# Paired heads on separate blocks of TensorE and a new order of a turn in a gated delta rule layer

### What does this kernel compute?

```python
def step(S, xs):
    q_t, k_t, v_t, g_t, beta_t = xs
    S = S * jnp.exp(g_t)[..., None, None]
    pred = jnp.einsum('bhk,bhkv->bhv', k_t, S)
    delta = (v_t - pred) * beta_t[..., None]
    S = S + jnp.einsum('bhk,bhv->bhkv', k_t, delta)
    o_t = jnp.einsum('bhk,bhkv->bhv', q_t, S)
    return (S, o_t)
...
qkvz = hidden_states @ W_qkvz
q, k, v, z = jnp.split(qkvz, ...)
mixed = _causal_conv_silu(jnp.concatenate([q, k, v], axis=-1), conv_weight)
beta = jax.nn.sigmoid(b_gate)
g = -jnp.exp(A_log) * jax.nn.softplus(a + dt_bias)
o = _gated_delta_rule(q, k, v, g, beta)      # q, k l2-normed
x = o * jax.nn.silu(zg)
x = x * jax.lax.rsqrt(var + EPS) * (1.0 + norm_weight)
return x.reshape(b_, t_, VALUE_DIM) @ W_out
# then layernorm, cross attention over 128 memory tokens, layernorm, feed-forward, layernorm
```

### What was edited?

- The two sequences of a step are laid out differently: sequence 1 has its four 32-row quarters in reverse order (`in_rows`, `eyes`, the silu of keys and values, the beta projection, the scores). Its system is then triangular the other way round, and each merge of it covers the opposite block of the array from that of sequence 0 (`STEP32`, `STEP64`). The products of a pair are issued alternately.
- Not shown in the diff below: the eye in both orders (`eyes`), the smaller tiles X32 and X64, the beta projection of sequence 1 by quarters, `turn_out` for one sequence at a time.
- The side matrices X32 and X64 hold a pair of units side by side on different partitions, so they have half the columns; copies into U are one for each sequence and block.
- The 16-wide product writes bank 3 (`x16_bank`) where it wrote the bank that it shared with the later products, and is issued at the end of the turn before.
- The value transposes and the right sides are two halves, `values(f, h)` and `right_side(f, h)`, put at separate places; the transposes of the output likewise.
- The order of the pieces of a turn is new on TensorE, ScalarE and VectorE.

```diff
@@ -209,9 +210,38 @@
 
             return mat[:, at:at + HB * n].rearrange("p (h n) -> p h n", n=n)
 
+        def pairs(mat, n):
+
+            return mat[:, 0:G * n].rearrange("p (g n) -> p g n", n=n)
+
+        def of_seq(mat, b):
+
+            return mat.rearrange("p (g b) t -> p b g t", b=NB)[:, b]
+
+        def in_rows(cols, b):
+
+            return cols if b == 0 else cols.rearrange("p (q t) -> p q t", t=Q)[:, ::-1, :]
+
+        def quarter(q):
+
+            return slice(q * Q, (q + 1) * Q)
+
+        STEP32 = ((0, 0, 1), (0, 2, 3), (1, 3, 2), (1, 1, 0))
+        TOP, LOW = slice(0, 2 * Q), slice(2 * Q, T)
+        STEP64 = ((0, TOP, LOW), (1, LOW, TOP))
+
+
+        def at_col(q):
+
+            return q % 2 * Q
+
         def out_bank(c, n):
 
             return bank[(2 - 2 * n) if c.it == STEPS - 2 else 6 + n]
+
+        def x16_bank(b):
+
+            return bank[1 if b.it == STEPS - 1 else 3]
 
         def x_bank(b):
 
...
@@ -510,15 +545,14 @@
                     last = nc.tensor.transpose(bank[6][:, cols], mixed[:, 1, cols], ident[:])
                 last.then_inc(qt_done, 1)
 
-            def values(f):
-
-                pe.wait_ge(silu_done, NCONV * f.it + 4)
-                for h, read in ((0, at_done), (1, mt_done)):
-                    pe.wait_ge(read, f.it + 1)
-                    for kb in range(G):
-                        cols = slice(kb * T, (kb + 1) * T)
-                        last = nc.tensor.transpose(bank[2 + h][:, cols], mixed[:, 2 + h, cols], ident[:])
-                    last.then_inc(vt_done, 1)
+            def values(f, h):
+
+                pe.wait_ge(silu_done, NCONV * f.it + 3 + h)
+                pe.wait_ge((at_done, mt_done)[h], f.it + 1)
+                for kb in range(G):
+                    cols = slice(kb * T, (kb + 1) * T)
+                    last = nc.tensor.transpose(bank[2 + h][:, cols], mixed[:, 2 + h, cols], ident[:])
+                last.then_inc(vt_done, 1)
 
             def x16(b):
 
...
@@ -526,12 +560,12 @@
                 pe.wait_ge(at_done, b.it + 1)
                 if b.it == STEPS - 1:
                     pe.wait_ge(z_done, 2 * STEPS)
-                elif b.it >= 1:
-                    pe.wait_ge(xg_done, 2 * b.it)
+                else:
+                    pe.wait_ge(rhs_done, 2 * b.it + 2)
                 for i in range(HB):
                     for q in range(NQ):
                         rows = slice(q * Q, (q + 1) * Q)
-                        last = nc.tensor.matmul(x_bank(b)[rows, i * BASE:(i + 1) * BASE], AT[b.par][rows, i, rows], T16[rows, i, 0:BASE],
+                        last = nc.tensor.matmul(x16_bank(b)[rows, i * BASE:(i + 1) * BASE], AT[b.par][rows, i, rows], T16[rows, i, 0:BASE],
                                                 start=True, stop=True)
                 last.then_inc(x_done, 1)
 
...
@@ -552,43 +586,46 @@
             def x32(b):
 
                 pe.wait_ge(t0_set, b.it + 1)
-                for i in range(HB):
-                    for q in (0, 2):
-                        rows, low = slice(q * Q, (q + 1) * Q), slice((q + 1) * Q, (q + 2) * Q)
-                        last = nc.tensor.matmul(x_bank(b)[low, i * Q:(i + 1) * Q], AT[b.par][rows, i, low], T64[rows, i, 0:Q],
+                if 1 <= b.it < STEPS - 1:
+                    pe.wait_ge(xg_done, 2 * b.it)
+                for g in range(G):
+                    for seq, q, l in STEP32:
+                        rows, low, i = quarter(q), quarter(l), g * NB + seq
+                        last = nc.tensor.matmul(x_bank(b)[low, g * Q:(g + 1) * Q], AT[b.par][rows, i, low],
+                                                T64[rows, i, at_col(q):at_col(q) + Q], start=True, stop=True)
+                last.then_inc(x_done, 1)
+
+            def merge32(b):
+
+                pe.wait_ge(u0_set, b.it + 1)
+                pe.wait_ge(xm_done, XM * b.it + 2)
+                for g in range(G):
+                    for seq, q, l in STEP32:
+                        rows, low, i = quarter(q), quarter(l), g * NB + seq
+                        last = nc.tensor.matmul(bank[7][rows, g * Q:(g + 1) * Q], X32[low, g, :], U[b.par][low, i, low],
+                                                start=True, stop=True)
+                last.then_inc(u_done, 1)
+
+            def x64(b):
+
+                pe.wait_ge(t1_set, b.it + 1)
+                for g in range(G):
+                    for seq, rows, low in STEP64:
+                        i = g * NB + seq
+                        last = nc.tensor.matmul(x_bank(b)[low, g * 2 * Q:(g + 1) * 2 * Q], AT[b.par][rows, i, low], T64[rows, i, :],
                                                 start=True, stop=True)
                 last.then_inc(x_done, 1)
 
-            def merge32(b):
-
+            def merge64(b):
+
+                pe.wait_ge(xm_done, XM * b.it + 3)
+                pe.wait_ge(u1_set, b.it + 1)
                 if 1 <= b.it < STEPS - 1:
                     pe.wait_ge(xgt_copied, 2 * b.it)
-                pe.wait_ge(u0_set, b.it + 1)
-                pe.wait_ge(xm_done, XM * b.it + 2)
-                for i in range(HB):
-                    for q in (0, 2):
-                        rows, low = slice(q * Q, (q + 1) * Q), slice((q + 1) * Q, (q + 2) * Q)
-                        last = nc.tensor.matmul(bank[7][rows, i * Q:(i + 1) * Q], X32[low, i, :], U[b.par][low, i, low],
+                for g in range(G):
+                    for seq, rows, low in STEP64:
+                        last = nc.tensor.matmul(bank[7][rows, g * 2 * Q:(g + 1) * 2 * Q], X64[low, g, :], U[b.par][low, g * NB + seq, low],
                                                 start=True, stop=True)
-                last.then_inc(u_done, 1)
-
-            TOP, LOW = slice(0, 2 * Q), slice(2 * Q, T)
-
-            def x64(b):
-
-                pe.wait_ge(t1_set, b.it + 1)
-                for i in range(HB):
-                    last = nc.tensor.matmul(x_bank(b)[LOW, i * 2 * Q:(i + 1) * 2 * Q], AT[b.par][TOP, i, LOW], T64[TOP, i, :],
-                                            start=True, stop=True)
-                last.then_inc(x_done, 1)
-
-            def merge64(b):
-
-                pe.wait_ge(xm_done, XM * b.it + 3)
-                pe.wait_ge(u1_set, b.it + 1)
-                for i in range(HB):
-                    last = nc.tensor.matmul(bank[7][TOP, i * 2 * Q:(i + 1) * 2 * Q], X64[LOW, i, :], U[b.par][LOW, i, LOW],
-                                            start=True, stop=True)
                 last.then_inc(u_done, 1)
 
             def solve(b):
...
@@ -702,50 +739,56 @@
                 if f is None and b is not None:
                     drain(b, c)
                     return
-                if b is not None:
-                    x16(b)
+                if f is not None and f.it == 0:
+                    gram(f, 1)
                 if f is not None:
-                    if f.it > 0:
-                        gram(f, 0)
-                    gram(f, 1)
+                    turn_queries(f)
+                    project(f, 3)
                 if b is not None:
                     merge16(b)
                 if f is not None:
-                    turn_queries(f)
-                    project(f, 3)
                     project(f, 4)
+                if f is not None and f.it > 0:
+                    gram(f, 1)
                 if b is not None:
                     x32(b)
-                if c is not None:
-                    turn_out(f, b, c)
-                    out_proj(c, 0)
-                if c is not None and c.it != STEPS - 3:
-                    out_proj(c, 1)
-                if b is not None:
-                    merge32(b)
-                if c is not None and c.it == STEPS - 3:
-                    out_proj(c, 1)
-                if f is not None and f.it == SUMMED:
-                    sum_over_partitions()
+                if f is not None and f.it > 0:
+                    values(f, 0)
                 if a is not None:
                     project(a, 0)
                 if b is not None:
+                    merge32(b)
+                if a is not None:
+                    project(a, 1)
+                if f is not None and f.it == 0:
+                    values(f, 0)
+                if a is not None and a.it == 0:
+                    spread_decays()
+                    gram(a, 0)
+                if c is not None:
+                    turn_out(f, b, c, 0)
+                if b is not None:
                     x64(b)
-                if f is not None and f.it == 0:
-                    project(a, 1)
+                if b is not None and c is None:
+                    pe.wait_ge(qsq_done, f.it + 1)
+                    keep_busy(16, 6)
+                if c is not None:
+                    turn_out(f, b, c, 1)
+                    out_proj(c, 0)
+                if f is not None and f.it == SUMMED:
+                    sum_over_partitions()
+                if c is not None:
```

(177 more changed lines are left out.)

95 lines of the change are left out of this document (52 added, 43 removed).

### Where does the old version spend its time?

How to read it: one execution, slowest core, us unless ns; L and a number is a source line. 1 busy time by engine, 2 the same in 40 slices (tenths; PEclk the granted TensorE clock), 3 DMA queues, 4 the chain that set the end, 5 groups by cost and what they waited for, 6 DMA issues and landing times. The chain is left out here.

```text
span 308.5 us, 8547 instructions; the slowest of 8 cores (302.1 to 308.5 us)
## 1 busy us (share of the span) xinstructions
PE 276.4 (90%) x3112; PEld 224.4 (73%) x3112; DVE 228.1 (74%) x805; ACT 187.1 (61%) x519; POOL 159.8 (52%) x364
## 2 busy tenths in 40 slices
PE   7795888799999999999998999999998598998882
PEld 6685676589768777886896688778866487887761
DVE  0389778866997898889789968997898338524783
ACT  1441393856777676779578766966775518363533
POOL 7036772878097838756773977287657700000000
PEclk9798999959999999999999999999999979999997
DMA  6338004800445072317404330711001000000001
GB/s 150 114 65 279 5 1 99 246 2 0 110 164 165 3 243 85 111 23 255 163 1 147 131 108 0 243 62 44 2 0 48 24 4 3 0 0 2 0 2 34
DMA packets 20137, 24.20 MB, mean 78 GB/s; under 512 B 1696, under 2 KB 15680, under 8 KB 20096
## 3 DMA queue, kind: packets, MB, share of 16 engines
q1 hardware_dynamic: 19504, 23.47, 24.4%
q10 hardware_dynamic: 592, 0.20, 0.3%
HBM read 23.36 MB, written 0.29 MB: 77 GB/s over the span
## 5 line engine op out<-in xcount | busy, mean ns | idle before, releaser
L1034 DVE SCALAR_TENSOR_TENSOR conv<-bank,taps_w,conv 128x254 f32<-128x254 f32 (+2 forms) x192 | 76.8, 468 | 7.8 <-ACT conv L797 7.6
L455 PE MATMUL bank<-xT,w_in 128*128 128x256 f32 x256 | 65.4, 402 | 2.8 <-issue 1.1
L455 PEld LDWEIGHTS bank<-xT,w_in 128*128 128x128 f32 x256 | 48.8, 201 | 10.6 <-issue 4.0
L373 POOL TENSOR_TENSOR own<-AT,half_of 32x256 f32<-32x256 f32 x32 | 28.5, 890 | 47.2 <-issue 39.3
L397 POOL TENSOR_TENSOR inv<-inv,prod 128x120 f32<-128x120 f32 (+14 forms) x120 | 46.3, 386 | 9.4
L394 POOL TENSOR_TENSOR prod<-rowb,inv 128x120 f32<-128x120 f32 (+14 forms) x120 | 38.7, 322 | 17.1 <-POOL inv L397 0.4
L797 ACT ACTIVATE conv<-bank,taps_w 128x256 f32<-128x256 f32 x62 | 25.8, 467 | 19.1 <-PE bank L455 19.1
L640 PE MATMUL bank<-wo,xgT 128*128 128x256 f32 x128 | 30.2, 386 | 2.8 <-ACT xgT L867 2.8
L460 PE MATMUL bank<-w_in,xT 128*128 128x512 f32 x64 | 30.2, 594 | 0.0
L640 PEld LDWEIGHTS bank<-wo,xgT 128*128 128x128 f32 x128 | 23.5, 190 | 7.4 <-ACT xgT L867 4.5
L810 ACT ACTIVATE mixed<-conv 128x512 f32<-128x512 f32 x32 | 20.0, 626 | 8.6 <-DVE conv L1034 8.0
(11 more groups left out here) (200 smaller groups left out, 531.4 us busy)
## 6 DMA issues: line engine op xcount, KB each, us to landing
w_in<-L_attn_W_qkvz SPq DMA_DIRECT2D x16, 512.0 KB, 7.3
w_in<-L_attn_W_qkvz SPq DMA_DIRECT2D x16, 256.0 KB, 5.2
wo<-L_attn_W_out SPq DMA_DIRECT2D x8, 512.0 KB, 4.2
egb<-eg_scratch SPq DMA_DIRECT2D x14, 256.0 KB, 7.6
w2s<-L_ffn_w SPq DMA_DIRECT2D x1, 704.0 KB, 5.6
w1s<-L_ffn_w SPq DMA_DIRECT2D x1, 640.0 KB, 5.4
w3s<-L_ffn_w SPq DMA_DIRECT2D x1, 640.0 KB, 4.9
x_sb<-x SPq DMA_DIRECT2D x1, 256.0 KB, 3.4
```

What stands on the lines that cost most here:

```text
L373: last = pool.tensor_tensor(own[rows].rearrange("p h n t -> p h (n t)"), AT[f.par][rows, :, rows], half_of[rows].rearrange("p (a n) t -> p ...
L455: last = nc.tensor.matmul(bank[j % 2][:, i * TOK:(i + 1) * TOK], w_in[f.par][:, k, tile_of(j, i), :], xT[:, k, :], start=(k == 0), stop=(k ...
L1034: dve.scalar_tensor_tensor(out=z[:, seqs, s:T], in0=y[:, seqs, 0:T - s], scalar=taps_w[:, TAPS - 1 - s, ch:ch + 1], in1=z[:, seqs, s:T], o ...
```

### What were the times without the change?

| | |
|---|---|
| median of 3 runs | 312.52 us (310.46 to 340.37) |
| the profiled execution's own time | 310.28 us |
| its span (slowest core) | 308.5 us; the other cores 302.1 to 305.8 |
| TensorE matmul busy | 276.4 us (90%) |
| TensorE weight loads busy | 224.4 us (73%) |
| VectorE busy | 228.1 us (74%) |
| ScalarE busy | 187.1 us (61%) |
| GpSimd busy | 159.8 us (52%) |

### What did the forecast say?

The prediction took TensorE to bound the steady turns: overlapping blocks save about 1.7 us a turn, 13 us over eight turns; some two thirds, 9 us, off 312 gives 303 us, range 295 to 311.

### Faster or slower?

The kernel now needs 4.7% less time.

| | before | after |
|---|---|---|
| median of the runs | 311.49 us (4 runs, 310.14 to 340.37) | 295.96 us (4 runs, 294.99 to 298.62) |
| ratio, 95% interval | | 0.953 (0.943 to 0.963) |
| span of the profiled execution | 308.5 us | 293.3 us (cores 290.1 to 293.3) |
| TensorE matmul busy | 276.4 us (90%) | 266.0 us (91%) |
| VectorE busy | 228.1 us | 227.9 us |

The kernel is 4.7% faster. The 340.37 us is a single slow execution, and ratios and intervals here leave such ones out. The first view is the busy time by windows of the changed kernel (columns as in the earlier trace rows).

A forecast was written before the change was run, and what follows sets the result against it.

The forecast's parts named there:

- That TensorE bounds, and that overlapping blocks take time from it: Steady turns: TensorE, busy 29.36 of 30 us, sets the turn; block products on independent blocks overlap, removing TensorE time.
- The size of the pass saving: Small products on TensorE: 64-wide to about 0.6 us, 32-wide to about 0.4, saving about 1.7 us a turn.
- The order "counted as keeping TensorE full, not as a gain": TensorE's queue: projections fill the chain's gaps and a third bank frees the 16-wide product; no gain of its own counted.
- a third of the pass saving lost to waits: Steady turns: VectorE's little slack turns part of the saving into waits; some two thirds of 13 us, 9 us, kept.
- The late wait that was to bring the kernel near 320 us: Reordered ScalarE and VectorE queues delay TensorE 1.5 us a turn beyond what is saved; near 320 us; slower 0.08.
- The side terms: Per turn: ScalarE's split copies and silus add +0.3 and about +0.6 us; VectorE gains about 0.4 and gives it back.
- the 32-wide copy: ScalarE's copy into U: from two of 373 ns to four at about 264 ns, +0.3 us a turn.
- VectorE's gains and losses: VectorE, each turn: half-width sides gain about 0.4 us, given back in split scores and transposes.

### Why was the prediction right, and where a step of it missed?

The forecast was 303 us, 295 to 311, from 312; measured were 295.96 us against 311.49, a ratio of 0.953 (0.943 to 0.963). The direction and the mechanism held; the gain was 15 us and not 9, and the result lies only 1 us inside the lower end of the range. Two sizes were off in opposite ways, so that the range holds it is in part luck.

**The cause.** TensorE bounds the steady turns, and each turn, from one 16-wide product to the next, went from 28.43 to 26.21 us. Of these 2.22 us 1.4 is pass time of the four small products (two 32-wide, two 64-wide), which now lie on opposite blocks of TensorE's array for the two sequences of a head, so that neighbours in the queue overlap: the 64-wide ones take 0.68 us where they took 1.14, the 32-wide ones 0.45 where they took 0.69. With the pairing taken out and all else kept, the kernel took 304.28 us and the turn 27.56 us in place of 26.21. With only the issue order of the same matmuls changed, so that neighbours share a block, it took 302.67 us. The rest, some 0.8 us, is the new order: by itself, without the pairing, it took 0.87 us from the turn (0.81 on the median core), in waits of TensorE for the output chain (0.23 and 0.40 us in the turn read) and smaller gaps. The two parts hold only together: in the old order the pairing gains nothing, as told below.

**That TensorE bounds, and that overlapping blocks take time from it**: right, and shown by those two kernels. The Trainium skill's page "TensorEngine Tiling (Array Packing)", section Key Properties, says that different tiles of the array can load weights and multiply in parallel; the trace agrees, 16 passes in 0.68 us on two blocks against 1.14 us on one. The same page, under PSUM Pressure, says that different row tiles cannot access the same PSUM bank simultaneously. Here the two blocks differ in rows and both write one bank, at different partitions, and their passes still overlap to 0.68 us, so for this case the measurement decides.

**The size of the pass saving**: forecast 1.7 us a turn (products of about 0.6 and 0.4 us), measured 1.40 (0.68 and 0.45 us). Half of 1.14 would be 0.57, and that was not reached. The term was 0.3 us a turn too large.

**The order "counted as keeping TensorE full, not as a gain", and a third of the pass saving lost to waits** (9 us taken of 13): this is the step that missed, in two ways. First, the order had a gain of its own, 1.9% (ratio 0.981, 0.976 to 0.986). It removed the standing waits, and in the first turn one of 2.14 us with what followed it: in the kernel before the granted clock was 0.60 from 61.5 to 70 us, behind that wait, and eight passes of a projection took 2.74 us in place of 1.99. That turn went from 31.21 to 27.16 us, but the start ahead of it became 3.62 us longer, so that little of it is left. Second, next to nothing of the saving was lost in the new order: from 120 to 150 us TensorE is busy 30.00 of 30 us, with VectorE at 28.3, and the turns with and without the pairing differ by 1.35 us where the passes differ by 1.40.

**The late wait that was to bring the kernel near 320 us** (roots behind the gate, the inverse's transpose ahead of the scores, 1.5 us a turn): it did not come. From 78 to 210 us the waits of TensorE's matmuls that the profile lists in the changed kernel add up to 0.5 us. Misplaced orders, told below, did end there, at 323 to 329 us.

**What the forecast had only by half: without the new order the pairing pays nothing.** It had the order as what keeps TensorE full, but gave the old order no price. Put into the kernel before by itself the pairing took 314.11 us, 1.3% slower (1.007 to 1.019), although the products shrank to the same 0.45 and 0.68 us. TensorE's saving turned into idle time: over 80 to 225 us the waits of its matmuls that the profile lists add up to 12.1 us where the kernel before had 3.7. Part of that, 3.3 and 1.1 us, is one stop for which the profile shows no cause; behind the longer one TensorE ran at a granted clock of 0.50 for 3.5 us, and that turn took 33.06 us. The other four took 28.2 to 29.0 us. On cores where the stop stays under 1 us the turns take 28.6 us against 28.2 before, so the pairing alone gains nothing even there, but the 1.3% is mostly this stop. In the old order the chain from the key product through the scores and GpSimd's inverse to the 16-wide product runs once around each turn and lasted 28.6 us in the paired kernel; the kernel before had just met it (inverse ready at 162.87 us, its transpose at 162.90). The new order starts that chain in the turn before: the key product at 124.05 us serves the 16-wide product at 156.74 us, so that it can last 32.7 us with turns of 26. So the 4.7% together is more than the sum of the parts, 1.9% gained by the order and 1.3% lost by the pairing (next to nothing on the cores without the long stop, whose spans of 305.2 and 305.3 us are those of the median core before).

**What stays open.** Which single piece of the order makes the pairing pay isn't settled, and probably no single one does. Moving only the key product and its scores a turn earlier made the old kernel 4.7% slower (the paired kernel of old order ended 4.5% slower than before), with VectorE's queue bringing the output gate, a side matrix and the row shuffles late. Moving the gate and the shuffles as well made the paired kernel 6.2% slower than before, with 3.75 us of waiting ahead of the 16-wide merge. Putting the key product and its scores a turn later again in the changed kernel made that 3.9% slower than before: TensorE waited 2.07 us for the 32-wide side matrix, which VectorE makes behind the shuffles. The chain around the turn was seen as the wait in the paired kernel of old order; that it alone decides was not shown, and the kernel at 6.2%, in which the inverse was ready 10 us ahead of its use, speaks against it. Why the stop of up to 3.7 us comes is open too. Of the pieces looked at, the third bank is the one that hardly matters: with the 16-wide product back in the shared bank the kernel took 296.68 us, 0.958 (0.952 to 0.964).

**The side terms.** ScalarE was to take 0.9 us more a turn, 0.3 of it for the 32-wide copy. That copy cost what was said: four of 268 ns, where there were two of 373. ScalarE's busy time rose by 5.6 us over the span, 0.7 us a turn, and TensorE did not wait for it in the steady turns. VectorE's gains and losses cancelled, 228.1 to 227.9 us.

### What carries over to other kernels?

When one engine is busy 98% of a turn, as TensorE was in the kernel before, look also for loops that run once around the turn through the other engines: a chain as long as the turn is a second bound just behind the first, and time taken from the first engine then comes back as waits. Small matmuls on one block of the array are worth pairing with independent work on the opposite block, issued alternately, once the order lets the saved time through. An order of several engines is one object: move a piece on one engine only with the pieces that it pushes back on the others, and judge it by the timeline of the bound engine, not by busy shares.

### What did the runs show of the hardware that was not expected?

A wait on TensorE can cost more than its length, as the granted clock can fall behind it. In the changed kernel with the key product a turn later, eight passes that take 1.99 us elsewhere took 2.85 us right behind a wait of 2.07 us, at a granted clock of 0.65 from 123.5 to 127 us. In the paired kernel of old order with key product, shuffles and gate moved, eight passes that take 1.89 us took 3.62 us behind a wait of 3.75 us, at 0.50 from 116.7 to 121.5 us. In the changed kernel, without such waits, the clock was 1.00 in every steady turn. It does not fall behind every wait. In the paired kernel of old order with only the key product earlier, two turns had the same waits, 1.29 and 0.69 us: one took 28.73 us at a clock of 1.00, the other, on another core, 31.63 us at 0.89. What decides between them these runs do not show. So the clock is a large part of why the misplaced orders cost 4 to 6%.

GpSimd is held up while VectorE does its scan. This is GpSimd's timeline in the kernel before, and in the changed one:

```profile
158.19 0.23 POOL L394 TENSOR_TENSOR prod<-rowb,inv 128x24 f32<-128x24 f32 x1
158.50 2.25 POOL L397 TENSOR_TENSOR inv<-inv,prod 128x24 f32<-128x24 f32 x1
...
162.93 1.32 POOL L410 COPY U<-V 32x128 f32<-32x128 f32 x4
```

```profile
146.89 0.23 POOL L430 TENSOR_TENSOR inv<-inv,prod 128x24 f32<-128x24 f32 x1
...
149.30 3.20 POOL L443 COPY U<-V 32x128 f32<-32x128 f32 x4
```

VectorE's scan runs from 158.43 to 160.71 us in the kernel before, and the step of the inverse that it meets takes 2.25 us where the same form takes 0.23 in the changed kernel: two microseconds inside the loop, in each of the four turns from 102 to 190 us. In the changed kernel the scan (149.04 to 151.38 us) meets the copies into U, 3.20 us in place of 1.32, which come behind the inverse. A smaller hold-up stays inside the inverse: a step of 128x80 took 1.34 us in place of 0.34 as it met VectorE's scaling of the output (`xg<-xg,fac`, 139.96 to 141.19 us). The "GPSIMD Engine Reference" of the Trainium skill, section Key points, says that GpSimd shares its SBUF interfaces with VectorE and contends with VectorE instructions that have two SBUF inputs; the scan has two, as has the scaling, and the trace agrees.
